# The rest unit of a Winograd convolution: two points in the array's two halves, both images in one matmul

### What does this kernel compute?

```
def _gn(v, G=32, eps=1e-5):                     # v: 32 x 192 x 56 x 56, float32
    g = v.reshape(B_, G, C_ // G, H_, W_)
    m = mean(g, axis=(2, 3, 4)); s = var(g, axis=(2, 3, 4))
    return ((g - m) / sqrt(s + eps)).reshape(v.shape)

out = x + conv3x3(_gn(x), weight, pad=1) + bias  # 192 channels in, 192 out
```

### Which lines change?

In the rest unit each half of the array used to hold one image, and a matmul covered one point of one image (227 or 170 columns). Now each half of the array holds one point, a matmul covers both images (454 or 340 columns), and the sums of both points lie in one PSUM bank, point 0 in partitions 0 to 63 and point 1 in 64 to 127. `prod_r` still wants image 0 in the lower partitions and image 1 in the upper, so ScalarE makes four copies of half the partitions in place of one copy of all. TensorE still waits for the rest copy of the stage before ahead of the whole unit.

```diff
--- before.py
+++ after.py
@@ -378,19 +378,17 @@
             def single(stage, j):
 
                 n, kp = TILES[j], j % 2
-                for chain in range(CHAINS):
-                    sides = [terms(stage, chain,
-                                   lambda s, part, kx, i=i: va[:, kp, i, part,
-                                                               s * n * WP + kx:(s + 1) * n * WP + kx - 1],
-                                   lambda s, which, kx, i=i: st[:, kp, i, which,
-                                                                s * n * WP + kx:(s + 1) * n * WP + kx - 1])
-                             for i in (0, 1)]
-                    for i_term, both in enumerate(zip(*sides)):
-                        for i, (lhs, rows_) in enumerate(both):
-                            mm = nc.tensor.matmul(ps[i * REST:(i + 1) * REST, R_BANK + chain, 0:n * WP - 1],
-                                                  lhs[:, P:CH], rows_,
-                                                  start=(stage == 0 and i_term == 0), stop=(i_term == TERMS - 1),
-                                                  skip_group_check=stage > 0)
+                chains = [terms(stage, chain,
+                                lambda s, part, kx: va[:, kp, :, part, s * n * WP + kx:(s + 1) * n * WP + kx - 1],
+                                lambda s, which, kx: st[:, kp, :, which, s * n * WP + kx:(s + 1) * n * WP + kx - 1])
+                          for chain in range(CHAINS)]
+                for i_term, both in enumerate(zip(*chains)):
+                    for chain, (lhs, rows_) in enumerate(both):
+                        to = ps[chain * REST:(chain + 1) * REST, R_BANK, 0:2 * n * WP]\
+                            .rearrange("p (i c) -> p i c", i=2)[:, :, 0:n * WP - 1]
+                        mm = nc.tensor.matmul(to, lhs[:, P:CH], rows_,
+                                              start=(stage == 0 and i_term == 0), stop=(i_term == TERMS - 1),
+                                              skip_group_check=stage > 0)
                 return mm
 
             pe.wait_ge(cleared, 1)
@@ -534,9 +532,15 @@
                                   ps[:, slot, 0:2 * n * WP].rearrange("p (t c) -> p t c", c=WP)[:, :, 0:W],
                                   unscale[:, 0:1]).then_inc(copied[slot], 1)
                 else:
-                    sums = ps[:, R_BANK:R_BANK + CHAINS, 0:n * WP].rearrange("p b (t c) -> p b t c", c=WP)
-                    nc.scalar.mul(prod_r[:, stage, :, 0:n * W].rearrange("p b (t c) -> p b t c", c=W),
-                                  sums[:, :, :, 0:W], unscale[:, 1:2]).then_inc(copied[R], 1)
+                    for chain in range(CHAINS):
+                        made = slice(chain * REST, (chain + 1) * REST)
+                        for i in (0, 1):
+                            sums = ps[made, R_BANK, i * n * WP:(i + 1) * n * WP]
+                            ins = nc.scalar.mul(prod_r[i * REST:(i + 1) * REST, stage, chain, 0:n * W]
+                                                .rearrange("p (t c) -> p t c", c=W),
+                                                sums.rearrange("p (t c) -> p t c", c=WP)[:, :, 0:W],
+                                                unscale[made, 1:2])
+                    ins.then_inc(copied[R], 1)
 
             act.wait_ge(cleared, 7)
             nc.scalar.activation(sd[:, 0:1], ones[:, 0:1], ACT.Sqrt)
```

### What does the profiler show before the change?

How to read it: one execution, slowest core, us unless ns; L and a number is a source line. 1 busy time by engine, 2 the same in 40 slices (tenths; PEclk the granted TensorE clock), 3 DMA queues, 4 the chain that set the end, 5 groups by cost and what they waited for, 6 DMA issues and landing times.

```text
span 1454.3 us, 50004 instructions
## 1 busy us (share of the span) xinstructions
PE 1387.1 (95%) x21804; PEld 1114.7 (77%) x21804; DVE 1345.8 (93%) x2420; ACT 916.3 (63%) x1538; POOL 121.8 (8%) x133
## 2 busy tenths in 40 slices
PE   1499999999999999999999999999999999999997
PEld 0387777777777888877888777888888778888887
DVE  6998999999999999989999899999999999999994
ACT  6276584856749486673947649485674947658342
POOL 1020020200002010020101001010010101002000
PEclk9999999999999999999999999999999999999999
DMA  6364848557385654838557384755838566483542
GB/s 190 111 168 124 229 112 234 141 147 220 94 244 136 185 168 131 242 86 247 149 167 190 98 238 129 201 162 137 238 85 250 142 176 172 123 241 100 136 127 78
DMA packets 85085, 238.00 MB, mean 164 GB/s; under 512 B 14720, under 2 KB 14848, under 8 KB 78720
## 3 DMA queue, kind: packets, MB, share of 16 engines
q1 hardware_dynamic: 84864, 234.79, 58.0%
HBM read 79.17 MB, written 77.07 MB: 107 GB/s over the span
## 4 chain that ended last, share of the span: by engine, by line
PE 69%; DVE 11%; ACT 6%; DMA 6%; POOL 3%; issue 2%; SPq 2%; DVEq 0%; ACTq 0%; POOLq 0%
PE ps L373 45%; PE ps L390 23%; ACT unread L452 3%; DMA out<-xt 3%; DMA xt<-x 2%; DVE diff L683 2%; DVE va L718 1%; DVE xt L758 1%; POOL pieces L634 1%; DVE vr L718 1%; DVE v L707 1%; POOL pieces L636 1%; ACT va L521 1%; DVE v L705 1%; DMA st<-vr 1%
## 5 line engine op out<-in xcount | busy, mean ns | idle before, releaser
L373 PE MATMUL ps<-va,ua 128*64 128x454 f16 (+2 forms) x6930 | 655.3, 333 | 17.4 <-DVE va L718 15.8
L373 PEld LDWEIGHTS ps<-va,ua 128*64 128x64 f16 x6930 | 406.6, 110 | 166.3 <-DVE va L718 16.3
L533 ACT ACTIVATE prod<-ps,unscale 128x336 f32<-128x336 f32 (+1 forms) x384 | 221.5, 583 | 238.7 <-PE ps L373 234.6
L390 PE MATMUL ps<-va,ua 128*64 128x227 f16 (+1 forms) x6912 | 363.3, 249 | 0.5 <-ACT prod_r L538 0.4
L390 PEld LDWEIGHTS ps<-va,ua 128*64 128x64 f16 x6912 | 315.9, 110 | 21.0 <-ACT prod_r L538 1.2
L373 PE MATMUL ps<-st,ur 128*64 128x454 f16 (+2 forms) x2310 | 262.5, 332 | 0.0
L718 DVE SCALAR_TENSOR_TENSOR va<-v,rstd,va 128x1008 f16<-128x1008 f32 (+1 forms) x128 | 184.6, 1442 | 35.6 <-ACT va L521 35.6
L538 ACT ACTIVATE prod_r<-ps,unscale 128x448 f32<-128x448 f32 (+1 forms) x192 | 112.3, 585 | 165.6 <-PE ps L390 164.9
L521 ACT ACTIVATE va<-v,rstd 128x1008 f16<-128x1008 f32 (+1 forms) x128 | 162.6, 1270 | 45.5 <-DVE v L711 44.6
L683 DVE TENSOR_TENSOR diff<-xt 128x896 f32<-128x896 f32 (+1 forms) x192 | 186.5, 971 | 0.2
L758 DVE SCALAR_TENSOR_TENSOR xt<-part,biases,xt 128x1792 f32<-128x1792 f32 (+3 forms) x128 | 184.6, 1442 | 0.1
(11 more groups left out here) (88 smaller groups left out, 1291.9 us busy)
## 6 DMA issues: line engine op xcount, KB each, us to landing
xt<-x SPq DMA_DIRECT2D x32, 1232.0 KB, 9.2
st<-vr SPq DMA_DIRECT2D x192, 171.1 KB, 3.4
out<-xt SPq DMA_DIRECT2D x64, 448.0 KB, 5.0
st<-vr SPq DMA_DIRECT2D x192, 128.4 KB, 3.5
out<-xt SPq DMA_DIRECT2D x64, 336.0 KB, 4.7
xt<-x SPq DMA_DIRECT2D x32, 616.0 KB, 13.0
out<-xt SPq DMA_DIRECT2D x64, 224.0 KB, 2.9
st<-vr SPq DMA_DIRECT2D x64, 171.0 KB, 4.1
```

Source lines behind the costliest of these rows:

```text
L373: mm = nc.tensor.matmul(to(side), lhs[:, side * REST:(side + 1) * REST], rows_, start=(start and i == 0), stop=(i == TERMS - 1), skip_grou ...
L390: mm = nc.tensor.matmul(ps[i * REST:(i + 1) * REST, R_BANK + chain, 0:n * WP - 1], lhs[:, P:CH], rows_, start=(stage == 0 and i_term == 0) ...
L533: nc.scalar.mul(prod[:, stage, slot, 0:2 * n * W].rearrange("p (t c) -> p t c", c=W), ps[:, slot, 0:2 * n * WP].rearrange("p (t c) -> p t ...
```

### How long did it take before?

| what | before |
|---|---|
| time, median of 3 runs | 1450.61 us (1449.59 to 1452.68) |
| the profiled execution's own time | 1456.09 us |
| its span | 1454.3 us |
| PE busy | 1387.1 us (95%), 21804 matmuls |
| DVE busy | 1345.8 us (93%) |
| ACT busy | 916.3 us (63%) |
| granted TensorE clock | 0.999 of full speed |

### Did it help?

The edit cost 6.3% of the run time.

| what | before | after |
|---|---|---|
| time, median | 1451.64 us | 1543.09 us |
| ratio, 95% interval | | 1.0627 (1.0608 to 1.0646) |
| span of the profiled execution | 1454.3 us | 1538.3 us |
| PE busy, matmuls | 1387.1 us, 21804 | 1396.7 us, 16428 |
| ACT busy, instructions | 916.3 us, 1538 | 1141.1 us, 2114 |

The change costs 91 us.

A forecast was written before the change was run, and what follows sets the result against it. The prediction took TensorE to bound the kernel; stalls of 2.3 us in each of 15 pairs, 34.5 us, less 5 us of TensorE gain, gave about +29 us: 1479 us, between 1459 and 1496.

The forecast's parts named there:

- the stretch where its queue has no pauses: Once per pair of images, while the next pair's moments are taken, ScalarE's queue runs from 691 to 727 us almost without pause.
- TensorE's gain: Rest unit: 28 matmuls of 454 columns replace 56 of 227, about 0.025 us less a stage, at most 5 us over 192.
- Four copies take 1.27 us, or 1.07 with 168 elements: ScalarE's rest copies: four replace one of 0.53 or 0.43 us, adding 0.75 or 0.65 us.
- Five copies fall into the stretch and about 1.2 us of pauses take some of it up: ScalarE while moments are taken: 3.45 us more copying, so the paired copy at 727.06 begins 2.25 us later.
- the 34.5 of the sum: Whole kernel: TensorE's stalls of 2.3 us in each of 15 pairs, 34.5 us, before subtracting 5 us.
- TensorE stalls about 1.5 us for its bank and then 0.8 us for VectorE: TensorE waits for the late paired copy's bank, then for VectorE's low part, pushed by 2.5 us: 2.3 us a pair.
- In calm steps the copies cost nothing: In most steps ScalarE waits for TensorE, so the longer rest copies there add no time.
- The strongest way to the other side: Half-partition copies follow closely, the queue's slack absorbs them, only TensorE's gain remains: 1446 us; faster by over 0.2% had chance 0.10.

### Why was the prediction wrong?

The direction and the place were right, the size was not: it forecast 1479 us, in a range up to 1496, and the time was 1543. The main cause of the outcome is ScalarE's four half-partition copies in the stretch where its queue has no pauses. With the old matmuls and only the copy cut in four, the kernel took 1544.7 us; with the new matmuls and one copy, which leaves the rest sums in the wrong halves, it took 1447.37.

**TensorE's gain (forecast: 0.025 us a stage, at most 5 us).** The step holds, and its size nearly. The rest unit went from 2.74 to 2.71 us in a four-tile step. The new matmuls with one copy brought about 3 us (ratio 0.9981, 0.9971 to 0.9990, so 1.4 to 4.2 us). In the changed kernel the gain can't be told from nothing: 1543.09 us with it and 1544.7 without, at ratios whose intervals overlap.

**Four copies take 1.27 us, or 1.07 with 168 elements (forecast, from a 0.1 us overlap of neighbours).** This step failed, and it is the largest error. They took 1.83 and 1.64 us to the next start, so the extra was 1.29 and 1.19 us where 0.75 and 0.65 were forecast. The overlap was taken from copies of all 128 partitions and holds for them: four such copies of 224 elements took 1.34 us. (That is 0.07 more than forecast: lengths of 0.63 and 0.54 us for 448 and 336 elements are 0.8 ns an element apart, not the 0.9 that was used, and so leave more than 0.11 us for each start.) Cut by partitions, and lower and upper half in turns, each copy starts only when the one ahead has ended, and so does the instruction behind the four: four starts, each 0.12 us later than with the overlap. With the four full copies the kernel took 1493.17 us, with the half ones 1544.7: 51.5 us of the loss. With both lower copies ahead of both upper ones it took 1517.59 us. The Trainium skill, page "ScalarE: Activation LUTs", section "What ACT_TABLE_LOAD costs", gives back-to-back ACTIVATEs an overlap of about 93 ns. The full copies here agree (0.45 us long, 0.335 from start to start), the half ones don't (0.44 us long, 0.46 from start to start). For VectorE the Trainium skill has a model, page "VectorE: DVE Perf Modes", section "Two Vector instructions with no wait between them": an instruction whose input or output starts in another 32-partition quadrant than the last one in that memory is held until all earlier ones have finished. Put to ScalarE's copies, it holds three of the four and the instruction behind in the alternating order, and one and the instruction behind in the grouped order; the 0.24 us between the two orders (1.83 and 1.59) agree with that. In the changed kernel the second of the four copies reads where the first one read and changes only where it writes, and it does not overlap either: the four, of 0.44 us each, take 1.79 to 1.81.

The trace before had a sign of this, in another part of ScalarE's timeline, small reads of PSUM for the moments:

```profile
718.93 0.18 ACT L475 ACTIVATE unsummed<-ps 128x3 f32<-128x3 f32 x1
718.98 0.21 ACT L475 ACTIVATION_READ_ACCUMULATOR unsummed<-ps 128x1 f32 x1
719.08 0.16 ACT L475 ACTIVATE unsummed<-ps 64x3 f32<-64x3 f32 x1
719.13 0.20 ACT L475 ACTIVATION_READ_ACCUMULATOR unsummed<-ps 64x1 f32 x1
719.36 0.17 ACT L475 ACTIVATE unsummed<-ps 64x3 f32<-64x3 f32 x1
719.54 0.20 ACT L475 ACTIVATION_READ_ACCUMULATOR unsummed<-ps 64x1 f32 x1
```

The lines come in twos. The second two, on the lower half, start at 719.08, 0.11 us before the instruction ahead ends (718.98 + 0.21). The third two, on the upper half, start at 719.36, after the end at 719.33, and their second instruction waits for the end of their first.

**Five copies fall into the stretch and about 1.2 us of pauses take some of it up (forecast).** Five is one too few, and the pauses are larger. Five copies lie ahead of the paired copy that TensorE waits for. But VectorE's low part of B waits for a high part that stands behind a sixth. That low part, not the paired copy, carries the delay around the loop.

The pauses up to that sixth copy came to 2.0 us before, counted as what the start of the next instruction is late with the overlap included: 0.24 ahead of the high part at 707.06, 1.00 ahead of that at 713.57, 0.24 ahead of the paired copy at 714.85 and 0.49 ahead of the sixth rest copy at 728.60. And there is a cost that the forecast did not have. A paired copy behind a high part, when it is the first to read PSUM after a copy on the upper half, starts 1.44 us after the high part where it was 1.30, and 1.16 after a shorter one where it was 1.04: 0.13 us, three times in the stretch. Before, then after:

```profile
700.66 1.41 ACT L521 ACTIVATE va<-v,rstd 128x1344 f16<-128x1344 f32 x1
701.96 0.54 ACT L533 ACTIVATE prod<-ps,unscale 128x336 f32<-128x336 f32 x1
...
728.60 0.63 ACT L538 ACTIVATE prod_r<-ps,unscale 128x448 f32<-128x448 f32 x1 [0.38 <-PE ps L390]
...
757.97 1.14 ACT L521 ACTIVATE vr<-v,rstd 128x1008 f16<-128x1008 f32 x1 [2.08 <-DVE v L711]
759.01 0.62 ACT L533 ACTIVATE prod<-ps,unscale 128x448 f32<-128x448 f32 x1
```

```profile
742.50 1.42 ACT L519 ACTIVATE va<-v,rstd 128x1344 f16<-128x1344 f32 x1
743.94 0.54 ACT L531 ACTIVATE prod<-ps,unscale 128x336 f32<-128x336 f32 x1
...
756.85 1.14 ACT L519 ACTIVATE vr<-v,rstd 128x1008 f16<-128x1008 f32 x1
758.01 0.64 ACT L531 ACTIVATE prod<-ps,unscale 128x448 f32<-128x448 f32 x1
```

So six copies cost 3 x 1.29 + 3 x 1.19 + 0.4 for the paired copies - 2.0 = 5.8 us, beside 5.98 measured in most pairs (6.25 in the pair shown). For four copies grouped by half it is 3 x 1.06 + 3 x 0.95 + 0.4 - 2.0 = 4.4, beside 4.50, and for four full copies 3 x 0.81 + 3 x 0.71 - 2.0 = 2.6, beside 2.72.

The distance from the start of the stretch to that low part in each kernel, and the time from one pair to the next, each as most pairs of its trace have it, against the loss of the whole kernel:

| kernel | stretch's start to low part of B | more than before | one pair to the next | more than before | loss of time / 15 |
|---|---|---|---|---|---|
| before | 37.50 us | | 86.15 us | | |
| half copies in first and last step only | 37.65 us | 0.15 us | 86.36 us | 0.21 us | 0.2 us |
| four full copies | 40.22 us | 2.72 us | 88.77 us | 2.62 us | 2.8 us |
| four half copies, grouped | 42.00 us | 4.50 us | 90.54 us | 4.39 us | 4.4 us |
| four half copies, alternating | 43.48 us | 5.98 us | 92.04 us | 5.89 us | 6.3 us |
| the change | 43.48 us | 5.98 us | 91.99 us | 5.84 us | 6.1 us |

Some pairs of each trace are up to 1.6 us longer, several of them with a wait for a DMA at the start of the stretch.

With the overlap as forecast, the four full copies still lost 42 us and not the 34.5 of the sum: that is the size of the error in the count and the pauses, together with copies that were 0.06 us a group longer than assumed.

**TensorE stalls about 1.5 us for its bank and then 0.8 us for VectorE (forecast).** Both stalls are there, at the places named: 2.3 us and 1.24 us. Two more came that were not named, 1.2 us for a paired copy in the second step and 0.48 us at the start of the third, since the delay had outgrown the slack there too. The four come to 5.2 us of the pair's 6.1; what the rest is stays open. The forecast let VectorE be late by 0.3 us for nothing at the end of the fourth step. It was early by only 0.1 us (TensorE started 0.34 us after VectorE's end before, and 0.22 us after it where it waited for VectorE), so nearly all of VectorE's delay comes through: 5.98 us of distance became 5.84 us of period.

**In calm steps the copies cost nothing (forecast).** Shown: half of all rest copies cut in four, in the first and last step of each pair, cost 3.1 us where the same cut everywhere cost 94. And one of these six copies of a pair falls into the stretch of the moments, where its 1.3 us added only 0.15, because the pauses there shrank by 1.1.

**The strongest way to the other side (copies so close together that the queue's slack takes them up).** It failed: the copies stood farther apart than assumed, not closer. Its time of 1446 us is what the matmuls do without the cut copies (1447.37).

### What carries over to other kernels?

- Cost a split instruction by its neighbours: when one copy becomes several over different partitions, count no overlap between them unless the trace shows one for the same change of partitions, and group those that start at the same partition (27 us here, from 1544.7 to 1517.59).
- An engine that is busy for 63% can be the limit for two fifths of each period (36 of 86 us here). Ask how long its queue is in that stretch, follow the delay to the last consumer (here a sixth copy ahead of VectorE's low part), and look at the slack of that consumer, not at the first wait that comes up.
- Added work can be free or dear by its place: the same cut cost 3 us in the calm steps and 94 us in all of them.

### What did the runs show of the hardware?

ScalarE's neighbouring copies overlap by about 0.1 us when they start at the same partitions (four of 224 elements in 1.34 us). A copy that starts at another partition than the one ahead starts only at its end, about 0.12 us later: 1.83 us for four in turns, 1.59 us for two and two. Another start partition on the written side alone is enough: in the changed kernel the second of the four copies differs from the first only in that, and four copies of 0.44 us take 1.79 to 1.81. After a copy on the upper half, a paired copy behind the next high part also lost its overlap (1.44 us after the high part's start in place of 1.30). It makes no difference to the time of the four whether the copy writes the partitions that it reads or crosses to the other half (1.81 us either way).
